# Moving one head's softmax denominator from a TensorE matmul to VectorE adds

## The chip, the cores and the metric

The kernel runs on the 8 cores of one Trainium2 chip. Each core takes one batch element and two of its four chunks of 1024 query rows, chosen so that the cores have like work under the causal mask. The time is the device time of the slowest core, in microseconds (us); lower is better.

## The reference

One recurrent layer on x of shape (4, 4096, 4096): a layernorm feeds both a 32-head attention with one shared key/value head and a causal mask with ALiBi slopes, and a quantised linear layer with silu; their product is added to x.

```python
xn = _layernorm(x)
q = (xn @ Wq).reshape(b, s, 32, 128)
k, v = split(xn @ Wkv)                       # one head of 128 each
scores = einsum('bqhd,bkd->bhqk', q, k) * 128 ** -0.5
bias = slopes[:, None, None] * (pos_k - pos_q)
attn = softmax(where(causal, scores + bias, -inf))
s = einsum('bhqk,bkd->bqhd', attn, v).reshape(b, s, h) @ Wo
w = (qweight * scales + scaled_zeros).reshape(O, I)
g = silu(xn @ w.T + bias)
x = x + s * g
```

## The kernel before

Each core runs stages that a barrier on all engines separates: A normalises rows and writes them to HBM (lines 282 to 338), B makes k and v transposed for both key ranges, C makes q and writes it, D transposes v and dequantises and transposes the quantised weight (line 534 loads it, lines 540 and 547 scale it with columns of c_sz on ScalarE and VectorE), then casts Wo. Stage E runs twice (s = 0, 1, the two query chunks): attention for two blocks of 512 queries, the Wo projection (line 785), the gate's projection (line 835) and their product. Stage F transposes the product and adds x.

The attention of one block of 512 queries is the part that matters here. It loops over 16 pairs of heads, and within a pair over key tiles j of 128 keys, from the first tile that either head's slope window reaches to the last. At each step j and for each head i of the pair:

- TensorE computes the scores for 128 keys and 512 queries into PSUM bank 2i or 2i+1 (line 698). Near heads (0 to 11) add the slope times distance with a second matmul (line 704); far heads need a second matmul only for the mask on the last four tiles (line 710).
- ScalarE takes the exponential into a bf16 tile of ppb (lines 723 and 728). Each head has two tiles of ppb, used in turn.
- One step later, in flush_avd, TensorE accumulates the output in bank 4+i (line 659), and the denominator (the sum of the exponentials over keys) is accumulated: for the first head by a matmul with a column of ones into one row of bank 6 (line 665), for the second by GpSimd, which adds the tile into the f32 tile accA (a cast at line 673 to start, adds at line 678).

At the end of a pair, for one head after the other: for the second head an f32 matmul with a column of ones sums accA over partitions (line 742); VectorE takes the reciprocal of the one row (line 746) and casts it to bf16 (line 749), TensorE broadcasts it to 128 partitions (line 753), VectorE copies that out (line 758) and multiplies the output with it (line 763).

Each engine executes its instructions in the order in which they are emitted, with explicit waits on semaphores. An exponential waits for the readers of the ppb tile that it overwrites (pp_free), a score matmul for the exponential that last read its bank (bank_free). Loads go through SP's DMA queue in order. The constants, c_sz (scales and zeros, 128 x 2048 f32, 1 MB) among them, are loaded first of all, ahead of the tiles of stage A, and c_sz stays allocated throughout.

Of the kernel before, what the change touches and what calls it, by code (L numbers as in the profile page):

```python
# [10 lines left out]
F32 = mybir.dt.float32  # L11
BF16 = mybir.dt.bfloat16
I32 = mybir.dt.int32
AF = mybir.ActivationFunctionType
ALU = mybir.AluOpType
# [191 lines left out]
def build_nc(stop_phase=9, taps=(), dparts=('vtr', 'dq', 'wo')):  # L207
    nc = bass.Bass("TRN2", target_bir_lowering=False)
    P = Prog()
# [12 lines left out]
    sz = din("sz", [128, 2048], F32)  # L222
    fb = din("fb", [128, 32], F32)
# [28 lines left out]
    c_bbase = E(nc.sbuf_tensor("c_bbase", [128, NBV], F32))  # L252
    c_sz = E(nc.sbuf_tensor("c_sz", [128, 2048], F32))
    c_fb = E(nc.sbuf_tensor("c_fb", [128, 32], F32))
# [4 lines left out]
    vt_s = [E(nc.sbuf_tensor(f"vt{s}", [128, SLOT_E[s]], BF16)) for s in range(2)]  # L259
    ppb = E(nc.sbuf_tensor("ppb", [128, 4 * 512], BF16))  # L260
    accA = E(nc.sbuf_tensor("accA", [128, 2 * 512], F32))
# [5 lines left out]
    with ExitStack() as stA:  # L267
# [6 lines left out]
        for dst, src in ((c_ident, ident), (c_bbase, bbase),  # L274
                         (c_sz, sz), (c_fb, fb), (c_simh, simh),
                         (c_onec, onescol), (c_oner, onesrow),
                         (c_onecf, onescolf)):
            P.emit("sync", lambda e, d=dst, s_=src: e.dma_start(out=d[:], in_=s_),
                   incs=[("aC", 16)])
# [12 lines left out]
        for i, (src, trow, tloc) in enumerate(tiles):  # L292
            pb = i % 2
            waits = []
# [204 lines left out]
    with ExitStack() as stD:  # L499
# [19 lines left out]
        stB.close()  # L519
        guardD = [("t", P.cnt["t"]), ("v", P.cnt["v"])]  # L520
        qwb = [ED(nc.sbuf_tensor(f"qwD{i}", [128, H], I32)) for i in range(2)]
        wfo = [ED(nc.sbuf_tensor(f"wfoD{i}", [128, H], BF16)) for i in range(2)]
# [81 lines left out]
    with ExitStack() as stE:  # L604
# [12 lines left out]
        for s in range(2):  # L617
# [6 lines left out]
            for qc in range(2):  # L624
# [21 lines left out]
                for g2 in range(16):  # L646
# [9 lines left out]
                    def flush_avd():  # L656
                        for (i_p, ppi_p, jj_p, ex_p, st_p, sp_p) in pend:
                            av = P.emit("tensor", lambda e, s_=s, jj=jj_p, pi=ppi_p, i_=i_p,
                                        st_=st_p, sp_=sp_p: e.matmul(  # L659
                                pb_[4 + i_][:], vt_s[s_][:, 128 * jj:128 * (jj + 1)],  # L660
                                ppb[:, 512 * pi:512 * (pi + 1)], start=st_, stop=sp_),
                                waits=[("s", ex_p), bank_free[4 + i_p]], incs=[("t", 1)])
                            if i_p == 0:
                                ac = P.emit("tensor", lambda e, pi=ppi_p,
                                            st_=st_p, sp_=sp_p: e.matmul(  # L665
                                    pb_[6][0:1, :], c_onec[:, 0:1],
                                    ppb[:, 512 * pi:512 * (pi + 1)], start=st_, stop=sp_),
                                    waits=[acc_guard[0]], incs=[("t", 1)])
                                last_ac[0] = ("t", ac)
                                pp_free[ppi_p] = [("t", ac)]  # L670
                            else:
                                if st_p:
                                    ac = P.emit("gpsimd", lambda e, pi=ppi_p: e.tensor_copy(  # L673
                                        out=accA[:, 512:1024],
                                        in_=ppb[:, 512 * pi:512 * (pi + 1)]),
                                        waits=[("s", ex_p), acc_guard[1]], incs=[("g", 1)])
                                else:
                                    ac = P.emit("gpsimd", lambda e, pi=ppi_p: e.tensor_tensor(  # L678
                                        out=accA[:, 512:1024],
                                        in0=accA[:, 512:1024],  # L680
                                        in1=ppb[:, 512 * pi:512 * (pi + 1)], op=ALU.add),
                                        waits=[("s", ex_p), last_ac[1]], incs=[("g", 1)])
                                last_ac[1] = ("g", ac)
                                pp_free[ppi_p] = [("t", av), last_ac[1]]
                            last_av[i_p] = av
                        pend.clear()

                    for j in range(j0, ntk):
                        units = []
                        for i, h in enumerate(heads):  # L690
                            if j < jmins[i]:
                                continue
                            sb = 2 * i + (actidx[i] % 2)
                            ppi = 2 * i + (actidx[i] % 2)
                            near = h <= NEAR_MAX
# [41 lines left out]
                    for i in range(2):  # L737
                        h = heads[i]
                        if i == 0:
                            dmm = last_ac[0][1]  # L740
                        else:
                            dmm = P.emit("tensor", lambda e: e.matmul(
                                pb_[7][0:1, :], c_onecf[:], accA[:, 512:1024],
                                start=True, stop=True),
                                waits=[last_ac[1], bank_free[7]], incs=[("t", 1)])
                        rc = P.emit("vector", lambda e, i_=i: e.reciprocal(  # L746
# [203 lines left out]
```

How the kernel before makes its waits and increments, by code:

```python
                    def body(eng):  # L168
                        for (_e, waits, fn, incs) in my_evs:
                            for (sname, v) in waits:
                                eng.wait_ge(sem_handles[sname], v)
                            ins = fn(eng)
                            for (sname, n) in incs:
                                ins.then_inc(sem_handles[sname], n)
```

## Time and profile before

| | |
|---|---|
| Median of three runs | 7448.6 us (7441.05 to 7470.27) |
| The profiled execution's time | 7469.93 us |
| Its span on the slowest core (core 5) | 7468.4 us |
| Spans of the eight cores | 7384.8 to 7468.4 us |
| Mean granted TensorE clock of core 5 | 0.830 of full speed |
| Busy: TensorE matmul, VectorE, ScalarE, GpSimd | 60%, 21%, 25%, 12% of the span |

The span is from the first to the last instruction of the core; the execution's time holds 1.5 us more. Busy shares are means over stages with different limits, so they don't tell what bounds a stage. The four attention stretches, about 3197 to 3625, 3643 to 4090, 5077 to 5601 and 5618 to 6150 us, are read each for itself.

### The profile page before, as it was taken

Reading aid. Unit: us, or ns where it says so; the run is one execution under the profiler, and the core shown is the slowest. Engines: PE = TensorE matmul, PEld = TensorE weight load, DVE = VectorE, ACT = ScalarE, POOL = GpSimd, SP = SyncE. Lnnn points to the kernel's source line nnn. Section 1 sums busy time; section 2 is a strip of 40 time slices with the busy share of each in tenths; the row PEclk is TensorE's granted clock in tenths of the full one; section 3 lists DMA queues with packets and bytes.
Section 4 is the critical chain, followed back from the end, with each engine's and each line's share of the span. In section 5 each row is a group of like instructions: output and inputs, shape, how many; then the busy total and the mean of one; then the engine's idle time right before and its main releaser. Section 6 shows DMA issues by size and latency. Waiting matters only on the chain.

```text
span 7468.4 us, 54186 instructions; the slowest of 8 cores (7384.8 to 7468.4 us)
## 1 busy us (share of the span) xinstructions
PE 4484.4 (60%) x18769; PEld 1787.8 (24%) x18769; DVE 1574.1 (21%) x1827; ACT 1838.6 (25%) x2712; POOL 868.0 (12%) x787
## 2 busy tenths in 40 slices
PE   0000555776698221057567996996786779969900
PEld 0000212322343220011112443441221224434400
DVE  4443001111001443233332000003323220000012
ACT  6775000000001441024345000002573560000000
POOL 0000000000000000024244000002462550000000
PEclk9999887888898555577778998997787889989955
DMA  7777777777543778910000335550000003355588
GB/s 276 300 293 259 137 141 151 158 149 150 111 96 106 214 211 276 334 33 1 28 1 10 92 93 114 113 115 32 1 1 28 1 5 93 98 111 113 118 226 228
DMA packets 1553308, 936.87 MB, mean 125 GB/s; under 512 B 1331602, under 2 KB 1487250, under 8 KB 1520018
## 3 DMA queue, kind: packets, MB, share of 16 engines
q1 hardware_dynamic: 1243794, 648.17, 35.3%
q10 hardware_dynamic: 309248, 285.24, 12.4%
q8 instruction: 156, 2.56, 0.1%
q14 instruction: 110, 0.90, 0.0%
HBM read 581.01 MB, written 251.66 MB: 111 GB/s over the span
## 4 chain that ended last, share of the span: by engine, by line
PE 55%; DMA 22%; DVE 13%; ACT 5%; SPq 3%; issue 2%; ACTq 0%; DVEq 0%
PE pbE L835 12%; PE pbE L785 12%; PE pqC L476 10%; DVE rd_f L746 6%; PE pbE L659 6%; PE pbE L698 5%; DMA wqrC<-wq 5%; DMA xA<-xkv 3%; DMA wobh<-wobD 3%; DMA xcF<-xq 3%; PE pbE L665 3%; DMA xntB<-xnh 3%; ACT wfoD L540 3%; DVE stA L301 2%; PE pbfD L560 2%
## 5 line engine op out<-in xcount | busy, mean ns | idle before, releaser
L476 PE MATMUL pqC<-xntqC,wqbC 128*128 128x512 bf16 x4096 | 940.5, 394 | 345.5 <-DVE wqbC L457 286.4
L835 PE MATMUL pbE<-attnTE,wftslE 128*128 128x512 bf16 x4096 | 889.4, 380 | 120.3 <-DMA wftslE<-wfth 120.3
L723 ACT ACTIVATE ppb<-pbE,bslE 128x512 bf16<-128x512 f32 x1264 | 797.9, 684 | 606.1 <-PE pbE L698 542.1
L785 PE MATMUL pbE<-attnTE,woslE 128*128 128x512 bf16 x4096 | 888.4, 380 | 18.8 <-DMA woslE<-wobh 18.8
L678 POOL TENSOR_TENSOR accA<-accA,ppb 128x512 f32<-128x512 f32 x719 | 828.8, 1153 | 292.2 <-ACT ppb L723 155.2
L698 PE MATMUL pbE<-qtsE,kt 128*128 128x512 bf16 x1528 | 579.0, 436 | 379.4 <-DMA tsbE<-tstk 379.4
L380 PE MATMUL pbigB<-xntB,wkv_bf 128*128 128x512 bf16 x384 | 168.5, 439 | 877.3 <-DMA xntB<-xnh 871.1
L746 DVE RECIPROCAL rd_f<-pbE 1x512 f32<-1x512 f32 x128 | 428.1, 3344 | 1237.5 <-PE pbE L665 1224.2
L476 PEld LDWEIGHTS pqC<-xntqC,wqbC 128*128 128x128 bf16 x4096 | 410.3, 101 | 875.8 <-issue 429.8
L659 PE MATMUL pbE<-ppb,vt 128*128 128x512 bf16 x1528 | 613.5, 408 | 10.4 <-DVE attnTE L763 9.4
L673 POOL CAST accA<-ppb 128x512 f32<-128x512 bf16 x64 | 39.0, 609 | 4983.9 <-ACT ppb L728 3516.6
L835 PEld LDWEIGHTS pbE<-attnTE,wftslE 128*128 128x128 bf16 x4096 | 401.6, 98 | 608.1 <-issue 128.9
L785 PEld LDWEIGHTS pbE<-attnTE,woslE 128*128 128x128 bf16 x4096 | 401.6, 98 | 505.7 <-issue 25.3
L753 PE MATMUL pbE<-rd_b,c_oner 1*128 1x512 bf16 x128 | 68.9, 538 | 512.1 <-DVE rd_b L749 512.1
L485 ACT CAST qstC<-pqC 128x512 bf16<-128x512 f32 x64 | 37.5, 586 | 1247.0 <-PE pqC L476 1247.0
L560 PE MATMUL pbfD<-c_ident,wfoD 128*128 128x128 bf16 x1024 | 129.5, 306 | 357.4 <-ACT wfoD L540 264.7
L301 DVE TENSOR_REDUCE stA<-xA 128x1 f32<-128x4096 f32 x64 | 282.9, 4420 | 288.8 <-DMA xA<-xkv 205.8
L665 PE MATMUL pbE<-ppb,c_onec 128*1 128x512 bf16 x745 | 293.1, 393 | 0.0
L698 PEld LDWEIGHTS pbE<-qtsE,kt 128*128 128x128 bf16 x1528 | 159.7, 107 | 533.9 <-issue 466.7
L380 PEld LDWEIGHTS pbigB<-xntB,wkv_bf 128*128 128x128 bf16 x384 | 41.6, 108 | 964.5 <-issue 939.1
L540 ACT ACTIVATE wfoD<-qwD,c_sz 128x128 bf16<-128x128 int32 x512 | 200.4, 479 | 292.2 <-DVE wfoD L547 253.0
L843 ACT ACTIVATE gtslE<-pbE,c_fb 128x512 bf16<-128x512 f32 x128 | 81.0, 684 | 775.5 <-PE pbE L835 775.5
(51 smaller groups left out, 2557.7 us busy)
## 6 DMA issues: line engine op xcount, KB each, us to landing
xA<-xkv SPq DMA_DIRECT2D x48, 2048.0 KB, 10.7
xnh<-xnA ACTq DMA_DIRECT2D x64, 1024.0 KB, 10.8
wqrC<-wq SPq DMA_DIRECT2D x32, 2048.0 KB, 18.7
qwD<-qw SPq DMA_DIRECT2D x32, 2048.0 KB, 9.0
worD<-wo SPq DMA_DIRECT2D x32, 2048.0 KB, 16.3
woslE<-wobh SPq DMA_DIRECT2D x64, 1024.0 KB, 8.7
wftslE<-wfth SPq DMA_DIRECT2D x64, 1024.0 KB, 9.7
xA<-xq SPq DMA_DIRECT2D x16, 2048.0 KB, 11.0
```

Of the source, the lines that this page charges most:

```text
L301: v1 = P.emit("vector", lambda e, p_=pb, st=st_: e.reduce_sum(out=st[:, 0:1], in_=xb[p_][:], axis=AX.X), waits=[P.dw(f"aX{pb}")], incs=[(" ...
L476: mm_done = P.emit("tensor", lambda e, jj=j, c_=ch, p_=pb: e.matmul(pq[:, 2048 * p_ + 512 * c_:2048 * p_ + 512 * (c_ + 1)], wqb[p_][:, 128 ...
L540: ws = P.emit("scalar", lambda e, o_=ot, g_=gg, p_=pb: e.activation(wfo[p_][:, 128 * g_:128 * (g_ + 1)], qwb[p_][:, 128 * g_:128 * (g_ + 1 ...
L560: trs = P.emit("tensor", lambda e, gg=g_, hf=half, uu=u, p_=pb: e.transpose(pbf[:, 1024 * hf + 128 * uu:1024 * hf + 128 * (uu + 1)], wfo[p ...
L659: st_=st_p, sp_=sp_p: e.matmul(pb_[4 + i_][:], vt_s[s_][:, 128 * jj:128 * (jj + 1)], ppb[:, 512 * pi:512 * (pi + 1)], start=st_, stop=sp_),
L665: st_=st_p, sp_=sp_p: e.matmul(pb_[6][0:1, :], c_onec[:, 0:1], ppb[:, 512 * pi:512 * (pi + 1)], start=st_, stop=sp_),
L678: ac = P.emit("gpsimd", lambda e, pi=ppi_p: e.tensor_tensor(out=accA[:, 512:1024], in0=accA[:, 512:1024], in1=ppb[:, 512 * pi:512 * (pi + ...
L698: st1=not (near or diag): e.matmul(pb_[b_][:], kt_s[s_][:, 128 * jj:128 * (jj + 1)], qts[:, 512 * h_:512 * (h_ + 1)], start=True, stop=st1),
L723: ex = P.emit("scalar", lambda e, b_=sb, pi=ppi, f_=fi, j_=j: e.activation(ppb[:, 512 * pi:512 * (pi + 1)], pb_[b_][:], AF.Exp, bias=bsl[: ...
L746: rc = P.emit("vector", lambda e, i_=i: e.reciprocal(out=rd_f[i_][:], in_=pb_[6 + i_][0:1, :]), waits=[("t", dmm), ("v", rcb_guard[i])], i ...
L785: mmw = P.emit("tensor", lambda e, h_=ht, qq=q_, p_=pbu, b_=bk: e.matmul(pb_[b_ + qq][:], wosl[p_][:, 128 * h_:128 * (h_ + 1)], attnT[qq][ ...
L835: bb=bkf: e.matmul(pb_[bb + qq][:], wftsl[p_][:, 128 * g_:128 * (g_ + 1)], b_[:, c_ + 512 * qq:c_ + 512 * (qq + 1)], start=(g_ == 0), stop ...
```

## The change

The first head's denominator is accumulated as the second head's is, but on VectorE: each of its tiles is added into the first half of accA, and at the end of the pair an f32 matmul with ones sums it into bank 6. The ones matmul of line 665 is gone. Each head has three tiles of ppb instead of two, and each of these is free once both the output matmul and the add have read it. c_sz is no longer loaded at the start; it is allocated and loaded in stage D, behind the transposes of v and ahead of the first load of the quantised weight on SP's queue, and ScalarE and VectorE each wait for it once.

```diff
-    c_sz = E(nc.sbuf_tensor("c_sz", [128, 2048], F32))
-    ppb = E(nc.sbuf_tensor("ppb", [128, 4 * 512], BF16))
+    ppb = E(nc.sbuf_tensor("ppb", [128, 6 * 512], BF16))
...
-                         (c_sz, sz), (c_fb, fb), (c_simh, simh),
+                         (c_fb, fb), (c_simh, simh),
...
         guardD = [("t", P.cnt["t"]), ("v", P.cnt["v"])]
+        c_sz = ED(nc.sbuf_tensor("c_sz", [128, 2048], F32))
+        dsz = P.emit("sync", lambda e: e.dma_start(out=c_sz[:], in_=sz),
+                     waits=guardD, incs=[("dSZ", 16)])
+        P.emit("scalar", lambda e: e.nop(), waits=[P.dw("dSZ")])
+        P.emit("vector", lambda e: e.nop(), waits=[P.dw("dSZ")])
...
-                            if i_p == 0:
-                                ac = P.emit("tensor", ... e.matmul(
-                                    pb_[6][0:1, :], c_onec[:, 0:1],
-                                    ppb[:, 512 * pi:512 * (pi + 1)], start=st_, stop=sp_),
-                                    waits=[acc_guard[0]], incs=[("t", 1)])
-                                last_ac[0] = ("t", ac)
-                                pp_free[ppi_p] = [("t", ac)]
+                            eng, sn = (("vector", "v"), ("gpsimd", "g"))[i_p]
+                            if st_p:
+                                ac = P.emit(eng, ... e.tensor_copy(
+                                    out=accA[:, 512 * i_:512 * (i_ + 1)],
+                                    in_=ppb[:, 512 * pi:512 * (pi + 1)]),
+                                    waits=[("s", ex_p), acc_guard[i_p]], incs=[(sn, 1)])
                             else:
...
+                                ac = P.emit(eng, ... e.tensor_tensor(
+                                    out=accA[:, 512 * i_:512 * (i_ + 1)],
+                                    in0=accA[:, 512 * i_:512 * (i_ + 1)],
+                                    in1=ppb[:, 512 * pi:512 * (pi + 1)], op=ALU.add),
+                                    waits=[("s", ex_p), last_ac[i_p]], incs=[(sn, 1)])
+                            last_ac[i_p] = (sn, ac)
                             last_av[i_p] = av
+                            pp_free[ppi_p] = [("t", av), last_ac[i_p]]
...
-                            ppi = 2 * i + (actidx[i] % 2)
+                            ppi = 3 * i + (actidx[i] % 3)
...
-                        if i == 0:
-                            dmm = last_ac[0][1]
-                        else:
-                            dmm = P.emit("tensor", lambda e: e.matmul(
-                                pb_[7][0:1, :], c_onecf[:], accA[:, 512:1024],
-                                start=True, stop=True),
-                                waits=[last_ac[1], bank_free[7]], incs=[("t", 1)])
+                        dmm = P.emit("tensor", lambda e, i_=i: e.matmul(
+                            pb_[6 + i_][0:1, :], c_onecf[:], accA[:, 512 * i_:512 * (i_ + 1)],
+                            start=True, stop=True),
+                            waits=[last_ac[i], bank_free[6 + i]], incs=[("t", 1)])
+                        acc_guard[i] = ("t", dmm)
```

## Rows read from the trace of the kernel before

**Rows 1.** Busy time in four attention stretches, summed: stretch length, then each engine
```profile
sum 1931.00, PE 1411.87 PEld 392.10 DVE 645.05 ACT 956.82 POOL 867.79; mean PE 352.97 PEld 98.02 DVE 161.26 ACT 239.20 POOL 216.95
```

**Rows 2.** Groups by line: names, shapes, count, busy us, mean ns, idle before
```profile
L678 POOL TENSOR_TENSOR accA<-accA,ppb 128x512 f32<-128x512 f32 x719 | 828.8, 1153 | 292.2 <-ACT ppb L723 155.2 <-ACT ppb L728 85.2 <-POOL accA L678 2.9
...
L665 PE MATMUL pbE<-ppb,c_onec 128*1 128x512 bf16 x745 | 293.1, 393 | 0.0
...
L704 PE MATMUL pbE<-tsbE,c_simh 128*128 128x512 bf16 x264 | 125.7, 476 | 0.0
L710 PE MATMUL pbE<-c_mstk,c_ident 128*128 128x512 bf16 x320 | 121.3, 379 | 0.0
...
L673 POOL CAST accA<-ppb 128x512 f32<-128x512 bf16 x64 | 39.0, 609 | 4983.9 <-ACT ppb L728 3516.6 <-PE pbE L704 994.6 <-ACT ppb L723 472.7
```

**Rows 3.** Timeline of a plain far step: start us, length us, engine, line, count
```profile
3861.03 7.65 ACT L723 ACTIVATE ppb<-pbE,bslE 128x512 bf16<-128x512 f32 x12 [1.06 <-PE pbE L698]
...
3861.30 0.38 PE L665 MATMUL pbE<-ppb,c_onec 128*1 128x512 bf16 x1
...
3861.61 0.39 PE L659 MATMUL pbE<-ppb,vt 128*128 128x512 bf16 x1
...
3861.83 0.59 PE L698 MATMUL pbE<-qtsE,kt 128*128 128x512 bf16 x2
...
3862.50 7.63 POOL L678 TENSOR_TENSOR accA<-accA,ppb 128x512 f32<-128x512 f32 x6 [1.17 <-ACT ppb L723]
...
3862.57 0.38 PE L665 MATMUL pbE<-ppb,c_onec 128*1 128x512 bf16 x1
```

**Rows 4.** Timeline of masked far steps: the output matmul of one step and the next
```profile
5304.35 0.38 PE L659 MATMUL pbE<-ppb,vt 128*128 128x512 bf16 x1
...
5306.06 0.38 PE L659 MATMUL pbE<-ppb,vt 128*128 128x512 bf16 x1
```

**Rows 5.** Timeline from the last exponentials of a pair to the next pair's
```profile
5307.59 1.27 ACT L723 ACTIVATE ppb<-pbE,bslE 128x512 bf16<-128x512 f32 x2 [0.44 <-PE pbE L710]
...
5309.06 1.15 POOL L678 TENSOR_TENSOR accA<-accA,ppb 128x512 f32<-128x512 f32 x1 [0.56 <-ACT ppb L723]
...
5309.40 3.35 DVE L746 RECIPROCAL rd_f<-pbE 1x512 f32<-1x512 f32 x1 [18.42 <-PE pbE L665]
5312.85 0.42 DVE L749 CAST rd_b<-rd_f 1x512 bf16<-1x512 f32 x1
...
5313.92 1.87 PE L742 MATMUL pbE<-accA,c_onecf 128*1 128x512 f32 x2
...
5321.18 1.27 ACT L723 ACTIVATE ppb<-pbE,bslE 128x512 bf16<-128x512 f32 x2 [12.32 <-PE pbE L698]
5321.39 0.69 DVE L763 TENSOR_TENSOR attnTE<-pbE,rs_f 128x512 bf16<-128x512 f32 x1
5322.00 0.61 POOL L673 CAST accA<-ppb 128x512 f32<-128x512 bf16 x1 [11.78 <-ACT ppb L723]
```

**Rows 6.** Windows early and later in one pair: busy times, then granted clock
```profile
5323.00:5325.00 2.00, 2.00 (x6) 0.59 (x4) 0.00 (x0) 1.66 (x3) 1.10 (x2) 0.50 0.00 0
5327.00:5337.00 10.00, 10.00 (x40) 2.99 (x38) 0.00 (x0) 9.91 (x16) 8.53 (x9) 1.00 0.01 2
```

**Rows 7.** Timeline early in a pair, around one ones matmul
```profile
3732.30 0.63 PE L659 MATMUL pbE<-ppb,vt 128*128 128x512 bf16 x1
...
3732.86 0.59 PE L665 MATMUL pbE<-ppb,c_onec 128*1 128x512 bf16 x1
3733.38 0.61 PE L659 MATMUL pbE<-ppb,vt 128*128 128x512 bf16 x1
```

**Rows 8.** Groups by line: VectorE's add of x in stage F
```profile
L885 DVE TENSOR_TENSOR osF<-xcF,sgtF 128x4096 f32<-128x4096 f32 x16 | 70.8, 4426 | 275.0 <-DMA xcF<-xq 258.3 <-DMA sgtF<-sgh 16.7
```

**Rows 9.** DMA issues: count, KB each, median us from issue to landing
```profile
qwD<-qw SPq DMA_DIRECT2D x32, 2048.0 KB, 9.0
...
xA<-xq SPq DMA_DIRECT2D x16, 2048.0 KB, 11.0
```

More of the change, by code:

```diff
@@ L662, in flush_avd @@
                                 waits=[("s", ex_p), bank_free[4 + i_p]], incs=[("t", 1)])
-                            if i_p == 0:
-                                ac = P.emit("tensor", lambda e, pi=ppi_p,
-                                            st_=st_p, sp_=sp_p: e.matmul(
-                                    pb_[6][0:1, :], c_onec[:, 0:1],
-                                    ppb[:, 512 * pi:512 * (pi + 1)], start=st_, stop=sp_),
-                                    waits=[acc_guard[0]], incs=[("t", 1)])
-                                last_ac[0] = ("t", ac)
-                                pp_free[ppi_p] = [("t", ac)]
-                            else:
[L672 to L676, printed above, removed]
-                                else:
[L678 to L684, printed above, removed]
@@ new lines, in flush_avd @@
+                            eng, sn = (("vector", "v"), ("gpsimd", "g"))[i_p]
+                            if st_p:
+                                ac = P.emit(eng, lambda e, pi=ppi_p, i_=i_p: e.tensor_copy(
+                                    out=accA[:, 512 * i_:512 * (i_ + 1)],
+                                    in_=ppb[:, 512 * pi:512 * (pi + 1)]),
+                                    waits=[("s", ex_p), acc_guard[i_p]], incs=[(sn, 1)])
+                            else:
+                                ac = P.emit(eng, lambda e, pi=ppi_p, i_=i_p: e.tensor_tensor(
+                                    out=accA[:, 512 * i_:512 * (i_ + 1)],
+                                    in0=accA[:, 512 * i_:512 * (i_ + 1)],
+                                    in1=ppb[:, 512 * pi:512 * (pi + 1)], op=ALU.add),
+                                    waits=[("s", ex_p), last_ac[i_p]], incs=[(sn, 1)])
@@ L738, in build_nc @@
                         h = heads[i]
-                        if i == 0:
-                            dmm = last_ac[0][1]
-                        else:
-                            dmm = P.emit("tensor", lambda e: e.matmul(
-                                pb_[7][0:1, :], c_onecf[:], accA[:, 512:1024],
-                                start=True, stop=True),
-                                waits=[last_ac[1], bank_free[7]], incs=[("t", 1)])
+                        dmm = P.emit("tensor", lambda e, i_=i: e.matmul(
[3 more added lines that the diff above has]
+                        acc_guard[i] = ("t", dmm)
                         rc = P.emit("vector", lambda e, i_=i: e.reciprocal(
```

## The prediction

> **What bounds the kernel now.** I first read the page's busy shares and the chain that ended last, to see which stages the change can touch. The bulk of the span is projections and weight preparation that the change leaves alone; it touches the four attention stretches, two small DMAs and nothing else. Then the busy time over those stretches [rows 1]: they last 1931 us together, and in them TensorE is busy 1412 us, ScalarE 957 us, GpSimd 868 us, VectorE 645 us. None is full, so the next question is what the time is made of.
>
> The groups by line give the counts [rows 2]. GpSimd adds 719 tiles and starts 64 sums: 783 key tiles for the second head of the pairs. The ones matmul of line 665 runs 745 times, once per key tile of the first head. 264 score tiles take a slope matmul (near heads, 128 of first heads and 136 of second heads by the windows in the code) and 320 a mask matmul. So, in steps of one key tile: 128 near and 160 masked far steps with both heads, 745 - 288 = 457 plain far steps with both heads, and 38 steps with the second head alone.
>
> The timeline gives the price of a step. In a plain far step TensorE issues line 665 at 3861.30 and again at 3862.57: 1.275 us a step [rows 3]. ScalarE seems to be full too, 12 exponentials in 7.65 us, but two exponentials of 0.68 us each end within 1.27 us [rows 5], so it can start one every 0.59 us and a pair every 1.18 us. TensorE sets 1.275 there. GpSimd is closer to the edge than either: 6 adds in 7.63 us is one every (7.63 - 1.15)/5 = 1.30 us. In a masked or near step the same matmul stands at 5304.35 and 5306.06, 1.71 us [rows 4], and TensorE sets it, since ScalarE waits 0.44 us for line 710 [rows 5]. With about 0.7 us for a single-head step the steps make 288 x 1.71 + 457 x 1.275 + 38 x 0.7 = 1102 us. The other 829 us is 64 pair ends of 12.95 us, and one pair end shows it [rows 5]: first exponential of the last step done at about 5308.27, first reciprocal at 5309.40, next pair's first exponential at 5321.18 after 12.3 us idle. That is 12.91 us; two reciprocals of 3.35 us are its core.
>
> **The change part by part.**
>
> *The ones matmul goes.* From line 659 at 3861.61 back to line 665 at 3861.30 is 0.31 us, line 665 itself takes the same, and the next matmul follows at 0.22 us [rows 3]. So without line 665 two consecutive matmuls of line 659 stand 0.22 us apart and not 0.62: 0.40 us of TensorE per step of the first head. In the 288 long steps that is 115 us off the path. In plain far steps TensorE falls from 1.275 to 0.875 us, and other engines take over: ScalarE at 1.18, GpSimd at 1.30. If nothing else changed these would cost between 457 x 0.02 = +9 us and -45 us, since GpSimd's last adds of a pair lie under the first reciprocal. I take -20. Each pair also starts with TensorE at half clock, 0.50 against 1.00 later [rows 6]; there the matmul's slot is 0.52 to 0.56 us [rows 7] instead of 0.31, worth about another 0.25 us in each of 64 pairs, 16 us.
>
> *VectorE now adds for the first head.* 745 operations (64 of them copies). No row shows this form at 512 columns. The same form (f32 from f32 and bf16, both in SBUF) takes 4.43 us at 4096 columns [rows 8], and a tensor-tensor operation of 512 columns with one input in PSUM 0.69 us [rows 5]: (4426 - 692)/3584 = 1.04 ns a column from 159 ns, so 0.69 us. The bounds are 0.42 us (the one-row cast [rows 5]) and 0.69; it is nearest the upper. VectorE alone can carry 0.69 in a step of 1.3 us.
>
> *What it does to GpSimd is the open price.* In all the trace VectorE never runs an operation with two SBUF inputs beside a GpSimd add. It does run others: the reciprocal from 5309.40 overlaps the GpSimd add of 5309.06, which stays at its usual 1.15 us [rows 5], but its input is in PSUM. So the add step of both engines is bounded below by the undisturbed 1.30 us and above by one after the other, 0.69 + 1.15 = 1.84 us, or 2.04 if the handing over costs as much as GpSimd now takes from an exponential's end (5308.86) to its add (5309.06), 0.2 us. I take 1.84, as a judgement: both operations stream two SBUF inputs, and the margin is thin, because GpSimd is already the slowest engine of the plain step, with only 0.14 us idle in it.
>
> The Trainium skill (page "SBUF — State Buffer", section "Who interferes with whom") says that a VectorE instruction with two SBUF inputs contends with a GpSimd instruction that reads SBUF, the second fully blocked until the first ends. By that rule the add step is the sum of both, the 1.84 us above, and the time is my forecast; by the undisturbed overlap in the trace it is 1.30 and the time is the first rival's. The overlap shown has at most one SBUF input on VectorE, which the same section calls free, so no row here tests the rule.
>
> *With 1.84 us per step* the exponentials run ahead until the three buffers per head (the change adds one) are full, then wait for the adds. The steps cost 745 x 1.84 + 38 x 1.30 = 1420 us against 1102. The pair end: the first copy can't start until VectorE has finished the last multiply at 5322.08, so 1.0 us after the first exponential [rows 5]; the adds take (n - 1) x 1.84 + 0.69 for n steps, less 0.54 for the cheaper cast on GpSimd (0.61 for 1.15); two steps at half clock add about 0.5; from the last add to the reciprocal 1.2 us; then the unchanged 11.78. Together 1.84 n + 12.79, so the pair end is 0.16 us shorter, 10 us over 64. Net 1420 - 1102 - 10 = +308 us.
>
> *The new f32 column sum.* The first head's sum now comes from an f32 matmul on accA after the last add, as the second head's does. That one takes 1.87 us in two passes [rows 5] at half clock; less than 1 us after busy TensorE I take half, 0.93 us. In the forecast it is inside the 1.2 us. Without contention it is on the path: exponential done, add 0.79 later, matmul done at 1.9, reciprocal at 2.05 us against 1.13 now, +0.93 us x 64 = +60 us. At half clock it would be +120. The second head's is issued as before, behind the first broadcast matmul, so GpSimd's last add stays covered by the 3.35 us reciprocal. If it came more than some 4 us late, it would show.
>
> *The load of c_sz moves.* 1 MB leaves the head of SP's queue; at 11.0 us per 2 MB tile load of the first stage [rows 9] its half of that is 5.5, and I take -3 us, since other small loads stand there too. It now precedes the first qw load, which takes 9.0 us for 2 MB [rows 9]: +4.5 us, with ScalarE and VectorE waiting for it and nothing else to run. Net about +1. Buffer sizes and guards cost nothing: they are waits on work long done.
>
> Sum: +309. The profiled execution took 7469.9 us, 21 above the median of 7448.6; on the median the forecast is 7758 us.
>
> **Rivals.**
>
> *1. No contention, faster.* VectorE and GpSimd add side by side. -115 - 20 - 16 + 60 + 1 = -90 us: 7359, with 7324 to 7400 by the bounds above. For it: every GpSimd add in the trace is 1.15 us, whatever VectorE does. Against: VectorE never does this there. Chance 0.28.
>
> *2. Partly serial.* Only part of each operation excludes the other. The time moves by 745 us per us of add step, and break-even is 1.84 - 309/745 = 1.43 us, only 0.13 above what GpSimd needs alone. At 1.6 us it is 7580. Chance 0.15, of which nearly half lies within 0.5% of no change.
>
> *3. The clock falls.* With a step of 1.84 us TensorE is busy about half, and might stay at half clock. Its six matmuls of a masked step, at twice the 0.21 us of full clock, are then 2.56 us instead of 1.84, +0.72 x 288 = +207: 7965. Against it: at half clock the four matmuls of a plain step would fill 1.71 of 1.84 us, so it would look busy, and TensorE gets back to 1.00 in each pair now [rows 6]. Chance 0.05.
>
> *4. A late column sum.* No contention, but the f32 matmul at half clock: -30 us, 7419, no change by measure. Short idle speaks against it; chance about 0.03, taken within the 0.28 above.
>
> **How the numbers follow.** Serial adds 0.52, partly serial 0.15, none 0.28, clock 0.05. The likeliest case gives 7758; its own range, add steps from 1.70 to 2.04, is 7650 to 7910. The range 7350 to 7910 reaches into the first rival and leaves about 0.1 below and 0.1 above. Under 0.5% (37 us) a measurement of this kernel tells nothing. Faster by more: 0.28 less the late sum, plus a little of rival 2, 0.28. Same: 0.08. Slower: the rest, 0.64.
>
> **What would show it.** In the changed kernel the GpSimd add or the VectorE add should be longer than 1.15 or 0.69 us, or wait for the other, and successive adds of one engine should stand 1.84 us apart in long pairs; ScalarE should wait for accA lines instead of TensorE. The four stretches should last about 2240 us together. A masked step at 1.31 us and adds of unchanged length would prove rival 1. A recip wait of 0.9 us more per pair shows the f32 sum. First qw tile about 4 us later and the first x tile about 3 us earlier show the moved load. What would make me wrong most is the step of the adds, then a VectorE add that is not 0.69 us.

## The result, and the profile after

The changed kernel is slower: its time is 1.016 of the kernel before, with a 95% interval of 1.010 to 1.022, some 119 us on 7448.6 (the forecast was +309). The whole range of the prediction, 7350 to 7910 us, holds it, and its sign was right. The likeliest case, 7758 us with a range of its own from 7650, was too dear. What came has the size of its second rival, the partly serial adds.

In some executions, whatever the kernel, the cores of one die are granted a lower TensorE clock and take longer; such cores and executions are left out of all numbers here, and since the changed kernel's profiled execution was one of them, its rows are those of core 0, on its other die, beside core 0 of before.

The attention of one block of queries lasts from the issue of its q load to the next one's, or to the first load of the Wo projection. These are the DMA issues on SP's queue of the kernel before, then of the changed one (start us, length us, line):

```profile
3148.28 0.38 SPq L630 DMA_DIRECT2D qtsE<-qth  x1
3596.94 0.37 SPq L630 DMA_DIRECT2D qtsE<-qth  x1
4066.90 424.70 SPq L776 DMA_DIRECT2D woslE<-wobh  x32
5026.25 0.36 SPq L630 DMA_DIRECT2D qtsE<-qth  x1
5566.58 0.36 SPq L630 DMA_DIRECT2D qtsE<-qth  x1
6122.23 272.30 SPq L776 DMA_DIRECT2D woslE<-wobh  x21
```

```profile
3125.29 0.38 SPq L634 DMA_DIRECT2D qtsE<-qth  x1
3590.85 0.37 SPq L634 DMA_DIRECT2D qtsE<-qth  x1
4087.85 423.95 SPq L770 DMA_DIRECT2D woslE<-wobh  x32
5045.68 0.36 SPq L634 DMA_DIRECT2D qtsE<-qth  x1
5630.75 0.36 SPq L634 DMA_DIRECT2D qtsE<-qth  x1
6235.82 162.73 SPq L770 DMA_DIRECT2D woslE<-wobh  x13
```

The four blocks took 448.7 + 470.0 + 540.3 + 555.6 = 2015 us and take 465.6 + 497.0 + 585.1 + 605.1 = 2153 us, +138 us. (These lengths hold the loads at the start of a block, which the four windows of [rows 1] leave out.) The later the block, and so the more key tiles it has, the more it loses. The attention alone loses more than the kernel does, because it also starts 23 us earlier than before; I come back to that.

The groups by line of the changed kernel, core 0 (columns as in [rows 2]):

```profile
L674 POOL TENSOR_TENSOR accA<-accA,ppb 128x512 f32<-128x512 f32 x719 | 978.4, 1361 | 177.5 <-ACT ppb L719 51.5 <-ACT ppb L724 44.4 <-POOL accA L674 3.9
...
L674 DVE TENSOR_TENSOR accA<-accA,ppb 128x512 f32<-128x512 f32 x681 | 868.8, 1276 | 231.3 <-ACT ppb L719 98.3 <-ACT ppb L724 83.9 <-DVE accA L674 1.3
...
L735 PE MATMUL pbE<-accA,c_onecf 128*1 128x512 f32 x256 | 203.8, 892 | 108.2 <-DVE accA L674 108.2
```

The GpSimd add went from 1153 ns [rows 2] to 1361, though nothing in its instruction changed. The VectorE add takes 1276 ns, where the form at 4096 columns [rows 8] gave 0.69 us for it. TensorE waits 108 us for the VectorE adds, 1.7 us a pair.

The timeline of the longest pair, 32 key tiles, in the last block of core 0:

```profile
6175.33 46.52 POOL L674 TENSOR_TENSOR accA<-accA,ppb 128x512 f32<-128x512 f32 x30 [0.31 <-ACT ppb L719]
6175.88 44.96 DVE L674 TENSOR_TENSOR accA<-accA,ppb 128x512 f32<-128x512 f32 x29 [0.31 <-ACT ppb L719]
...
6184.48 1.27 ACT L719 ACTIVATE ppb<-pbE,bslE 128x512 bf16<-128x512 f32 x2 [0.29 <-POOL accA L674]
```

Both engines are busy without a gap at the same time: 29 VectorE adds from 6175.88 in 44.96 us and 30 GpSimd adds in 46.52 us. Either way one add every (46.52 - 1.4)/29 = 1.56 us. Once the exponentials have filled the three tiles of each head, they wait in each step for GpSimd's add to free one. So the adds set the step: 1.56 us, where it was 1.275 [rows 3]. That is above GpSimd's own 1.30 and below the 1.84 of one after the other.

Where the 1.56 comes from can be read off four adds that follow each other in this pair, taken one by one:

```profile
6186.60 1.46 DVE L674 TENSOR_TENSOR accA<-accA,ppb 128x512 f32<-128x512 f32 x1
6187.65 1.42 POOL L674 TENSOR_TENSOR accA<-accA,ppb 128x512 f32<-128x512 f32 x1
6188.16 1.46 DVE L674 TENSOR_TENSOR accA<-accA,ppb 128x512 f32<-128x512 f32 x1
6189.21 1.42 POOL L674 TENSOR_TENSOR accA<-accA,ppb 128x512 f32<-128x512 f32 x1
```

They end at 6188.06, 6189.07, 6189.62 and 6190.63. Each GpSimd add ends 1.01 us after the VectorE add that was running when it started, and each VectorE add 0.55 us after such a GpSimd add. Alone they take 1.15 and 0.69. So the later one waits until the earlier one has ended, and only its first 0.14 us run beside it. The step is 0.55 + 1.01 = 1.56 us. This holds for the whole trace of core 0: each of the 745 VectorE and 783 GpSimd operations ends at its own start plus its length alone, or, where the other engine was running when it started, 0.14 us less than that length after the other's end, whichever is later, with no exception over 0.02 us. 601 and 598 of them are held up. The one that starts first keeps its length: no such operation is longer than alone by more than 0.01 us.

A pair end of the changed kernel, core 0, second block, to be laid beside [rows 5]:

```profile
3839.83 1.27 ACT L719 ACTIVATE ppb<-pbE,bslE 128x512 bf16<-128x512 f32 x2 [0.29 <-PE pbE L694]
...
3840.74 4.22 DVE L674 TENSOR_TENSOR accA<-accA,ppb 128x512 f32<-128x512 f32 x3 [0.46 <-ACT ppb L719]
...
3841.39 0.69 ACT L719 ACTIVATE ppb<-pbE,bslE 128x512 bf16<-128x512 f32 x1 [0.29 <-POOL accA L674]
...
3845.11 1.16 PE L735 MATMUL pbE<-accA,c_onecf 128*1 128x512 f32 x2 [2.51 <-DVE accA L674]
3846.38 3.35 DVE L740 RECIPROCAL rd_f<-pbE 1x512 f32<-1x512 f32 x1 [1.42 <-PE pbE L735]
```

The exponentials run ahead of the adds and then the adds drain: the last exponential ends at 3842.08, the last VectorE add at 3844.96, and the first reciprocal starts at 3846.38. The exponential that this reciprocal needs is one of the two before the last one, and ended by 3841.10, 5.3 us before it; before the change it was 1.1 us [rows 5].

Each of the 60 intervals from one pair's first reciprocal to the next pair's, within a block, can be cut in three (core 0 of both traces, my sums):

| part of the interval | before, us | changed, us |
|---|---|---|
| first reciprocal to the next pair's first exponential | 702 | 714 |
| first to last exponential of the pair | 1112 | 1048 |
| last exponential to the first reciprocal | 36 | 224 |

The exponentials themselves take less time than before, since three tiles let them run ahead. The loss stands behind them, where the remaining adds and the column sum are waited for.

### The profile page after: what moved, and what is told of

It reads as the page before. It is cut to its first block, busy times and chain, and to the rows that moved or that the text cites. A ratio compares the mean times of both kernels' runs of the same rounds, so it can differ in the third digit from the quotient of the medians.

```text
span 7710.5 us, 55906 instructions; the slowest of 8 cores (7476.7 to 7710.5 us)
## 1 busy us (share of the span) xinstructions
PE 4539.1 (59%) x18152; PEld 1809.6 (23%) x18152; DVE 2471.8 (32%) x2572; ACT 1820.5 (24%) x2712; POOL 1017.4 (13%) x787
## 4 chain that ended last, share of the span: by engine, by line
PE 46%; DVE 21%; DMA 20%; ACT 5%; issue 3%; SPq 3%; POOL 0%; DVEq 0%; ACTq 0%; POOLq 0%
PE pbE L829 13%; PE pbE L779 12%; PE pqC L475 9%; DVE accA L674 9%; DVE rd_f L740 6%; DMA wqrC<-wq 4%; DMA xA<-xkv 3%; DMA wobh<-wobD 3%; DMA xntB<-xnh 3%; DMA xcF<-xq 3%; PE pbE L735 3%; ACT wfoD L544 3%; PE pbE L694 2%; DVE stA L300 2%; PE pbfD L564 2%
## 5 line engine op out<-in xcount | busy, mean ns | idle before, releaser
L829 PE MATMUL pbE<-attnTE,wftslE 128*128 128x512 bf16 x4096 | 981.5, 408 | 120.1 <-DMA wftslE<-wfth 120.1
L674 POOL TENSOR_TENSOR accA<-accA,ppb 128x512 f32<-128x512 f32 x719 | 978.0, 1360 | 179.0 <-ACT ppb L719 50.1
L779 PE MATMUL pbE<-attnTE,woslE 128*128 128x512 bf16 x4096 | 962.7, 402 | 18.8 <-DMA woslE<-wobh 18.8
L719 ACT ACTIVATE ppb<-pbE,bslE 128x512 bf16<-128x512 f32 x1264 | 780.2, 696 | 740.3 <-PE pbE L694 665.8
L674 DVE TENSOR_TENSOR accA<-accA,ppb 128x512 f32<-128x512 f32 x681 | 869.1, 1276 | 232.0 <-ACT ppb L719 96.3
L663 PE MATMUL pbE<-ppb,vt 128*128 128x512 bf16 x1528 | 573.1, 406 | 145.8 <-ACT ppb L719 103.7
L829 PEld LDWEIGHTS pbE<-attnTE,wftslE 128*128 128x128 bf16 x4096 | 423.2, 103 | 678.3 <-issue 431.0
L842 DVE TENSOR_TENSOR sgslE<-gtslE,stslE 128x1024 bf16<-128x1024 bf16 x64 | 44.3, 692 | 1060.2 <-ACT gtslE L837 1060.2
L481 DVE CAST qstC<-pqC 128x512 bf16<-128x512 f32 x64 | 44.3, 692 | 986.0 <-PE pqC L475 986.0
L784 DVE CAST stslE<-pbE 128x512 bf16<-128x512 f32 x64 | 44.3, 692 | 935.8 <-PE pbE L779 935.8
```

Source lines behind the costliest of these rows:

```text
L663: st_=st_p, sp_=sp_p: e.matmul(pb_[4 + i_][:], vt_s[s_][:, 128 * jj:128 * (jj + 1)], ppb[:, 512 * pi:512 * (pi + 1)], start=st_, stop=sp_),
L674: ac = P.emit(eng, lambda e, pi=ppi_p, i_=i_p: e.tensor_tensor(out=accA[:, 512 * i_:512 * (i_ + 1)], in0=accA[:, 512 * i_:512 * (i_ + 1)], ...
L719: ex = P.emit("scalar", lambda e, b_=sb, pi=ppi, f_=fi, j_=j: e.activation(ppb[:, 512 * pi:512 * (pi + 1)], pb_[b_][:], AF.Exp, bias=bsl[: ...
L779: mmw = P.emit("tensor", lambda e, h_=ht, qq=q_, p_=pbu, b_=bk: e.matmul(pb_[b_ + qq][:], wosl[p_][:, 128 * h_:128 * (h_ + 1)], attnT[qq][ ...
L829: bb=bkf: e.matmul(pb_[bb + qq][:], wftsl[p_][:, 128 * g_:128 * (g_ + 1)], b_[:, c_ + 512 * qq:c_ + 512 * (qq + 1)], start=(g_ == 0), stop ...
```

## The experiments

All kernels here load plain blocks of the same shape where the kernel before transposes xnh and sgh on the way in; they leave out the transpositions. Compute instructions, their shapes and the attention's traffic are unchanged. So their bases are a plain-load copy of the kernel before and one of the changed kernel, and what is compared is the attention length defined above. The table has the middle value of the cores, to within 1 us; the cores of one kernel differ by up to 10 us, the middle values of kernels with equal attention (before, b0, e4, e5) by 1.

| kernel | attention us | pairs near / far us | times us (runs) |
|---|---|---|---|
| b0: before, plain loads | 2012 | 447 / 1403 | 7319 |
| a0: changed, plain loads | 2150 | 459 / 1529 | 7434 to 7470 (6) |
| e1: VectorE sums in PSUM | 2001 | 459 / 1374 | 7322 |
| e2: no GpSimd, ones matmul for head 2 | 2091 | 466 / 1459 | 7406 |
| e3: two ppb tiles | 2140 | 458 / 1518 | 7538 |
| e4: before, c_sz moved | 2012 | | 7332 to 7360 (3) |
| e5: e4 with three ppb tiles | 2012 | | 7328 |
| e6: both adds on VectorE | 1933 | 437 / 1333 | 7249 to 7259 (3) |
| e7: GpSimd casts only | 1925 | 436 / 1326 | 7227 |
| e8: VectorE casts only | 1982 | | 7303 |
| e10: e6 with a new pair end | 1692 | | 6982 |

The third column adds the times between first reciprocals of successive pairs, 5 intervals per block among near heads and 10 up to the far ones. In the changed kernel itself the near ones cost 459 against 446 us and the far ones 1528 against 1403: nearly all of the loss is in the far pairs. The last column has single runs where no count stands, and e3's, at 7538, has cores from 7420 to 7537 us, so the attention column is the surer one.

**The two bases.** (No edit but the loads.)

> Base for the experiments: the kernel before, but each transposing load of xnh and sgh is a plain load of a block of the same shape, so the kernel leaves out these transpositions and its output differs. Attention, counts and shapes of all compute instructions are unchanged. All theories: the four attention stretches last 1931 us as before; the other stages, where the loads were waited for, get shorter.

> The changed kernel with the same plain loads (transpositions left out). All theories: it stands 1.0 to 2.2% above the plain-load base, as the change stands above before; attention stretches about 2070 us, adds of 1.45 us on VectorE and 1.42 us on GpSimd (medians) and a long step of 1.52 us. If the attention is not longer here, the plain loads are no base for these experiments.

Measured: attention 2012 us (2015 on core 0 of before) and 2150 us (2153 of the changed kernel). The adds have the medians of the changed kernel, 1417 ns on GpSimd and 1455 on VectorE, and its longest pair repeats 30 adds in 46.51 us. The times, 7434 to 7470 against the base's single 7319, are 1.6% to 2.1% apart. I had expected 2070, which mixed up the window of [rows 1] with the longer measure; the difference of 138 us is the one to compare. The bases serve.

**e1: the same sum with one SBUF input.**

```diff
-  accA[:, 0:512] = accA[:, 0:512] + ppb tile        (VectorE, both in SBUF)
+  pb_[6][:]      = pb_[6][:] + ppb tile             (VectorE, one in PSUM)
...
+  accA[:, 0:512] = pb_[6][:]                        (VectorE, once a pair)
```

> The changed kernel with plain loads, but VectorE accumulates the first head in PSUM bank 6 (one SBUF input, one PSUM input) and copies it to accA at the end of a pair. Theory 1 (two-input adds on VectorE and GpSimd share SBUF reads and stretch each other): VectorE's add stays at 0.69 us and GpSimd's at 1.15, the long step is about 1.30 us, the copy adds 0.8 us a pair, and the time is 30 to 60 us below the plain-load base. Theory 2 (the loss is the chain at the pair end, column sum and VectorE in series): the time stays above the base by 1% or more, since that chain is one copy longer.

Measured: 2001 us, 149 below the changed kernel and 11 below the base. The same line for both engines, core 5:

```profile
L678 POOL TENSOR_TENSOR accA<-accA,ppb x719: 1150/1153/1159, 3060.0 to 5963.8; 128x512 f32<-128x512 f32 x180
L678 DVE TENSOR_TENSOR pbE<-pbE,ppb x681: 698/700/700, 3059.1 to 5961.3; 128x512 f32<-128x512 f32 x171
```

The three numbers are the shortest, the median and the longest in ns. No add of 719 is stretched, none of 681. The work is the same, on the same two engines at the same time (382 of VectorE's 521 us overlap GpSimd's), with the accumulator in another memory; with the copy it is even more. So the waiting comes from where the operands lie, as theory 1 says. e1 moves both the read and the write of the accumulator out of SBUF. That it is the read is shown by the copy at the pair end, which writes the same 128 x 512 of f32 into SBUF: all 64 copies run beside GpSimd adds, for 0.63 us in the middle case, and the copies keep their 0.69 us and the adds their 1.15. The chain at the pair end is longer here by the copy (0.69 us and 0.1 to start), up to 50 us over the pairs, so by estimate the waiting costs 150 to 200 us in the changed kernel. Theory 2, the chain alone, is out. The gain over the base, 11 us of attention and none in the single times, was smaller than theory 1's 30 to 60 us. The far pairs won 29 us, the near ones lost 12. The three parts of the near pairs tell why: their exponentials take 165 us against 193 in the base, but from the last exponential to the first reciprocal it is 49 us against 14, which is the chain with copy and column sum.

**e2: GpSimd idle, TensorE does the second head.**

```diff
-  second head: GpSimd adds the tile to accA[:, 512:1024]
+  second head: pb_[7][0:1, :] += ones.T @ tile      (TensorE)
```

> The changed kernel with plain loads, but the second head's denominator is accumulated by the ones matmul on TensorE (into bank 7); GpSimd does nothing. Theory 1: VectorE's add, alone on SBUF, takes 0.69 us; TensorE's steps are those of before, 1.275 and 1.71 us; the pair end has the f32 column sum on the path, about 0.9 us x 64 = 60 us, less 0.3 us a pair for the second head's, which goes: 30 to 60 us above the plain-load base. Theory 2: the loss of the change stays whole, some 120 us.

Measured: 2091 us, 79 above the base, 1.23 us a pair (expected 30 to 60). VectorE's adds are 691/692/694 ns. This kernel saves TensorE nothing (it has 38 more ones matmuls than the base), so it shows what the f32 column sum costs: from the last exponential to the first reciprocal it is 1.79 us on average, where it is 0.61 in the base, 1.18 x 64 = 76 us. Its pair end, core 5:

```profile
5002.55 1.08 ACT L734 ACTIVATE ppb<-pbE 128x512 bf16<-128x512 f32 x2 [0.62 <-PE pbE L710]
...
5003.32 0.69 DVE L684 TENSOR_TENSOR accA<-accA,ppb 128x512 f32<-128x512 f32 x1 [1.01 <-ACT ppb L734]
...
5004.30 1.02 PE L748 MATMUL pbE<-accA,c_onecf 128*1 128x512 f32 x2
5005.43 3.35 DVE L753 RECIPROCAL rd_f<-pbE 1x512 f32<-1x512 f32 x1 [1.42 <-PE pbE L748]
```

The add ends at 5004.01, the sum starts at 5004.30 behind the other head's ones matmul and takes 1.02 us at full clock, the reciprocal starts at 5005.43: 1.42 us after the add.

**e3: two tiles of ppb.**

```diff
-  ppi = 3 * i + (actidx[i] % 3)
+  ppi = 2 * i + (actidx[i] % 2)
```

> The changed kernel with plain loads and two ppb tiles per head instead of three. Theory 1: the adds set the step at 1.52 us with either number, and what the exponentials lose of their lead the pair end wins back, so the attention stretches (barrier to barrier, start of the load of the score tables to the next) stay at 2149 us, within 15. Theory 2 (the third tile only makes the backlog at the pair end): below 2110. A third outcome, above 2170, would say that the third tile hides handing over.

Measured: 2140 us, 10 below the changed kernel. Theory 1 holds: the third tile neither feeds the adds nor causes the loss. With it the exponentials of the 60 intervals take 53 us less than in e3, and 64 us more pass from the last of them to the first reciprocal. Part of that is the column sum: TensorE idles 1.7 us before it on average and not 0.85, and 23 of the 64 sums take over 1.5 us instead of 12. In e3's longest pair that sum takes 1.02 us after 0.95 us of idle, in the changed kernel's 1.86 after 2.51:

```profile
6157.50 1.86 PE L735 MATMUL pbE<-accA,c_onecf 128*1 128x512 f32 x2 [2.51 <-DVE accA L674]
```

**e4 and e5: the edits beside the adds.** e4 is the base with c_sz loaded in stage D, e5 adds the third tile of ppb.

> Kernel before with plain loads and only the load of c_sz moved to stage D. By the prediction +1 us against the plain-load base (7319 us undisturbed), attention 2012 us, stage D 4.5 us longer and stage A some 3 us shorter. Rival: the attention of the change starts some 22 us earlier than in before on each core of the undisturbed die; if the moved load does that, this kernel starts it 20 us earlier than the base (3044 to 3069 us) and ends near 7297.

> Kernel before with plain loads, c_sz moved, and three ppb tiles per head; denominators as before. TensorE sets every step at 1.275 and 1.71 us, so a third tile gives nothing: attention 2005 to 2015 us against 2012. If it falls below 1990, part of what the vector-only kernel gains is from the third tile.

Measured: 2012 us of attention in both. In e4 the load is issued at 2261.0 us on core 0, 1.8 us ahead of where the base issues its first qw load, and stage D up to the first Wo load takes 450.2 us, the base 448.3, so the load costs about 2 us there. The times lie within 41 us of the base's single one, and e5 with the same load within 9; no gain, and no loss that I could tell. e4 starts its attention at 3037 to 3079 us, the base at 3044 to 3069: no sign that the moved load makes it start early. In the changed kernel the shift arises between the kv load and stage D, where the change edits nothing. It may be no more than the spread between executions: e6 below was profiled twice, and its attention starts at 3087 and at 3051 us on core 0, 5 to 35 us apart on cores 0 to 3. With one profile of each kernel it stays open.

**e6: both heads on VectorE.**

```diff
-  eng, sn = (("vector", "v"), ("gpsimd", "g"))[i_p]
+  eng, sn = "vector", "v"
```

> The changed kernel with plain loads, both heads' adds on VectorE, GpSimd idle. Each add alone takes 0.69 us (or 0.80 from start to start as in dependent chains). Theory 1: unstretched adds of 0.69 us, a long step of 1.4 to 1.6 us, so the attention is about as long as the change's 2149 us, although the contention is gone: VectorE then carries both. If one exclusive lock per instruction ruled, the change's step would have been 1.84 and this kernel would be clearly faster than it.

Measured: 1933 us, 217 below the changed kernel and 79 below the base. I had expected it to be as long as the change's: wrong, because I priced a VectorE add at 0.69 us or more from start to start. Core 5:

```profile
5548.62 6.46 DVE L676 TENSOR_TENSOR accA<-accA,ppb 128x512 f32<-128x512 f32 x10 [0.41 <-ACT ppb L721]
...
5555.77 3.35 DVE L742 RECIPROCAL rd_f<-pbE 1x512 f32<-1x512 f32 x1 [0.69 <-PE pbE L737]
```

Ten adds, of the two heads in turn, take 6.46 us: (6.46 - 0.68)/9 = 0.64 us from one to the next. These are masked steps, in which TensorE's six matmuls repeat after 1.30 us, so that is not yet VectorE's own pace. In the longest pair it is full:

```profile
5883.69 33.80 DVE L676 TENSOR_TENSOR accA<-accA,ppb 128x512 f32<-128x512 f32 x56 [0.21 <-ACT ppb L721]
```

(33.80 - 0.68)/55 = 0.60 us from one add to the next, less than the length of one; where an add follows the one whose result it reads, as in the changed kernel, it starts 0.80 us after it at the least. A step costs VectorE 1.20 us. So one engine alone carries both sums faster than two engines that wait for each other, at 1.56. Of the 60 intervals the exponentials' part is 158 us shorter than in the base, and the way from the last exponential to the first reciprocal 68 us longer.

> The same kernel as e6_allvec (plain loads, both heads' adds on VectorE, GpSimd idle), now timed in rounds. Its first profile has attention stretches of 1933 us against 2012 of the plain-load base and 2150 of the change. Theory 1 expects undisturbed runs of about 7240 to 7260 us against 7319 for the base and 7434 to 7470 for the change. If the first run was a stroke of luck, these come above 7300.

Measured: 7253 and 7249 us, 0.976 of the kernel before (0.970 to 0.983), where the changed kernel with plain loads stands at 1.0035 (1.0011 to 1.0059) and the base's one run, 7319 us, at about 0.985. The attention lasts 1931 to 1937 us again.

**e7 and e8: which operations collide.** One engine only casts each tile into a scratch tile, so that head's denominator is left out.

```diff
-  accA half = accA half + tile
+  junk = tile                          (e7: on GpSimd; e8: on VectorE)
```

> The changed kernel with plain loads; GpSimd only casts each tile of the second head into a scratch tile (0.61 us alone, one SBUF input) instead of adding, so the second head's denominator is left out (it divides by a constant). Theory 1 (the two engines' read streams are served in turn, fixed parts overlap): streams of 0.45 us (cast) and 0.53 us (VectorE's add) fit in the exponentials' step of 1.24 us, VectorE's add reads 0.7 to 1.15 us where they overlap, and the step falls from 1.52 to about 1.24. Exclusive lock for whole instructions: 0.61 + 0.69 = 1.30 us a step.

> The changed kernel with plain loads; VectorE only casts each tile of the first head into a scratch tile (0.43 us alone, one SBUF input in its fast mode), so the first head's denominator is left out; GpSimd adds as in the change. Theory 1, if a fast-mode cast also uses the shared reads: stream of 0.27 us beside GpSimd's 0.98, step about 1.30 to 1.40, GpSimd's add 1.25 to 1.42. If such a cast doesn't touch GpSimd: adds of 1.15 us and a step of 1.30. Exclusive lock: 0.43 + 1.15 = 1.58 us.

Lines of e7 and then e8, both engines, core 5 (shortest, median, longest in ns):

```profile
L675 POOL CAST junkE<-ppb x783: 609/613/1007, 3080.1 to 5906.1; 128x512 f32<-128x512 bf16 x196
L684 DVE TENSOR_TENSOR accA<-accA,ppb x681: 691/692/901, 3081.0 to 5905.5; 128x512 f32<-128x512 f32 x171
```

```profile
L675 DVE CAST junkE<-ppb x745: 415/1172/1199, 3054.6 to 5937.0; 128x512 f32<-128x512 bf16 x187
L684 POOL TENSOR_TENSOR accA<-accA,ppb x719: 1150/1153/1394, 3057.0 to 5938.1; 128x512 f32<-128x512 f32 x180
```

In e7 the attention falls to 1925 us, with a step of 1.16 us in the longest pair (expected 1.24). Little is stretched, but that is no sign that the two operations get along: they mostly take turns. In 705 of 745 cases they overlap by less than 0.2 us. Where they meet, the later one waits here too:

```profile
5885.08 0.61 POOL L675 CAST junkE<-ppb 128x512 f32<-128x512 bf16 x1 [0.83 <-ACT ppb L729]
5885.35 0.89 DVE L684 TENSOR_TENSOR accA<-accA,ppb 128x512 f32<-128x512 f32 x1 [0.46 <-ACT ppb L729]
```

The cast ends at 5885.69, the add at 5886.24, the same 0.55 us after it.

In e8 the attention is 1982 us. GpSimd's add keeps its 1153 ns, while VectorE's cast goes from 415 ns to a median of 1172. None of my cases for e8 fits. Single rows (core 5, longest pair) show the rule of the changed kernel again:

```profile
5910.87 1.15 POOL L684 TENSOR_TENSOR accA<-accA,ppb 128x512 f32<-128x512 f32 x1
5911.11 1.19 DVE L675 CAST junkE<-ppb 128x512 f32<-128x512 bf16 x1
5912.16 1.15 POOL L684 TENSOR_TENSOR accA<-accA,ppb 128x512 f32<-128x512 f32 x1
```

The cast starts during an add and ends 0.28 us after it, its usual 0.43 less 0.14. GpSimd's next add starts 0.14 us after the last one, with 0.14 us of the cast left, and that much runs beside a first part without harm. So the cast waits in 601 of 745 cases and GpSimd in 2 of 783, although the rule is the same for both. The streams of 0.45, 0.27 and 0.98 us in these expectations are assumptions of theory 1 that no run measures.

**e10: the pair end.** Its 12.95 us in each of 64 pairs, 829 us, are the largest single term of the attention in the prediction's sum, so I tried it too, on top of e6.

```diff
-  column sum (128x1 ones) -> reciprocal of one row -> cast
-  -> broadcast matmul -> copy -> multiply
+  f32 matmul with a 128x128 block of ones -> reciprocal (128 rows) -> multiply
```

> e6_allvec plus a new pair end: the f32 matmul on accA uses a 128x128 block of ones, so it sums over keys and broadcasts at once; VectorE takes the reciprocal of that bank and multiplies; the one-row reciprocal, its cast, the broadcast matmul and the copy go, and TensorE no longer waits for VectorE before the next pair's scores. If the pair end is bounded by that chain, VectorE becomes the bound: 24 adds of 0.65 us and twice 4.2 us, 24 us a pair, attention about 1620 us and a time near 6950. If the reciprocal on 128 rows is slower than on one row (3.35 us), the gain shrinks by 128 times the difference; if TensorE's half clock at the start was the bound, it stays above 1800.

Measured: 1692 us of attention and 6982 us in a single run, 4.6% below the base's run and the fastest of all. Core 5:

```profile
5142.27 1.96 PE L740 MATMUL pbE<-accA,onesqE 128*128 128x512 f32 x4 [0.38 <-DVE accA L679]
5143.47 3.36 DVE L745 RECIPROCAL rs_f<-pbE 128x512 f32<-128x512 f32 x1 [0.75 <-PE pbE L740]
5146.94 0.69 DVE L749 TENSOR_TENSOR attnTE<-pbE,rs_f 128x512 bf16<-128x512 f32 x1
5147.73 3.36 DVE L745 RECIPROCAL rs_f<-pbE 128x512 f32<-128x512 f32 x1
5151.19 0.69 DVE L749 TENSOR_TENSOR attnTE<-pbE,rs_f 128x512 bf16<-128x512 f32 x1
```

The reciprocal of 128 rows takes 3.36 us, as that of one row did (3.35 [rows 5]), and the first multiply follows it at once. The attention fell by 241 us, less than the 313 I gave, which took VectorE as full all the time; where it is not full I haven't traced.

## Why the prediction was right, and where it was off

- **What bounds the kernel**: right. TensorE set the steps. In e6, without the ones matmul and without GpSimd in the way, the exponentials' part is 158 us shorter than in the base; the forecast's terms for TensorE's saving (115 + 20 + 16) are 151. The case of the first rival, both engines adding unstretched, is e1: 11 us below the base, by estimate some 60 without its copy, where the rival had -90.
- **What the VectorE add does to GpSimd**: the mechanism of the likeliest case, one after the other, was right. Its size was off, and this is the term that made the forecast too high. The step was put at 0.69 + 1.15 = 1.84 us, with up to 0.2 more for handing over. It is 1.56, because each operation's first 0.14 us run under the end of the other's: handing over gains 0.28 us and costs nothing. So the second rival has the right number, but its picture, two operations that partly share, is not what the trace shows. That it hangs on VectorE's second SBUF input is shown by e1.
- **The price of the step**: the second rival says 745 us per us of step. But the pair end, 1.84 n + 12.79, holds one step less than n, and its constant is 14.63 less the step; the price is 745 - 64 = 681 us. The sum with 1.56 is then 745 x 1.56 + 49 - 1102 for the steps and +8 for the pair ends, +118 us.
- **The Trainium skill's rule** (page "SBUF — State Buffer", section "Who interferes with whom"), that the second of the two engines is fully blocked: borne out, but for the first 0.14 us. That two SBUF inputs on VectorE contend with a GpSimd read, and that one does not, agrees with a0 and e1. The sum of both lengths is too dear by twice the 0.14 us, 1.56 against 1.84.
- **The column sum**: too cheap in the forecast. I took 1.2 us from the last add to the reciprocal, with 0.93 us for the f32 matmul at full clock. By e2 it is 1.42, with 1.02 for the matmul. In the changed kernel (core 0) it is 1.58 on average, from 1.27 to 2.12: +0.38 us a pair or 24 us. The long drain of the adds leaves TensorE idle for up to 2.5 us, and 22 of the 64 sums then take over 1.5 us. The granted clock is 0.50 over the one of 1.86 us at 6157.50, and 0.82 over the one of 1.16 us at 3845.11. After the same 2.5 us others take 1.02, so the wait alone does not settle it. I had this as a rival only without contention; it comes with it. The rest of the pair end was taken as unchanged, and is 0.2 us longer, 14 us.
- **The whole**: 118 + 24 + 14 = 156 us, where the attention got 138 longer. The sum takes every add as held up, and 144 of VectorE's 745 are not. By the same sum the near pairs should have lost next to nothing, and they lost 13 us. So the total is closer than its parts. That the measured time fell into the range has a share of luck: the range was stretched down to 7350 us for the case without contention, which did not come.
- **Moved load and third tile**: as forecast, nothing that counts (e4, e5), and the third tile costs the changed kernel 10 us (e3).
- **Rival 3, the clock**: out. From 6186 to 6206 us, in the longest pair, the granted clock is 1.00, though TensorE idles 0.54 us in each step.
- **Open**: the 23 us by which the changed kernel reached its attention early.

## What to carry to other kernels

An add moved off the busiest engine is not free on an idle one: ask which memory its operands lie in and who reads there at the same time. When two engines stretch each other, look at single instructions and at when they end: the ends tell waiting from sharing, the mean lengths don't. Two engines adding from SBUF at once needed 1.56 us where each alone needs 0.69 and 1.15, and VectorE alone, with independent adds in turn, did two in 1.20. If both must run, put the accumulator of the VectorE sum in PSUM. And before shaving 0.4 us off a step, look at the 12.9 us between the groups of steps: rearranging that chain gave more than three times what the best form of this change did.

## What the runs showed of the hardware that was not expected

- A VectorE add with two SBUF inputs and a GpSimd add wait for each other as wholes, but for the first 0.14 us of the later one: of those held up, the VectorE add ends 0.55 us after the GpSimd add's end, the GpSimd add 1.01 us after the VectorE add's. A pair of them takes 1.56 us.
- The same holds for a VectorE cast from SBUF to SBUF (0.43 us alone), which ends 0.28 us after the GpSimd add that it met, with a median of 1.17 us in e8, while GpSimd's adds stay at 1.15.
- Writing SBUF from PSUM on VectorE (the copy of e1) does not disturb a GpSimd add, nor the add the copy.
- Independent VectorE adds of 0.68 us start 0.60 us apart, dependent ones 0.80 us or more.
- The reciprocal of 512 columns takes 3.35 us on one row and 3.36 us on 128.
